# One chunk's similarities added into a copy of A, half of the last product in split form, and a finish in halves

## The edit

One chunk of A2 is formed: its part of A is copied in HBM during the first pass, GpSimd adds its 2,048 similarities (16 indirect transfers with addition) to the copy during the search, and the last pass reads that chunk, now the last in order, from the copy. Its gather is left out. Of the 48 blocks of the last pass, 24 go as three products of rounded (float32r) parts instead of one float32 product; ScalarE writes the rounded part of A both to SBUF and, a quarter block at a time, to PSUM, from where VectorE subtracts it. The features are split likewise. The last search group is finished in two halves, its scaling moves from GpSimd to ScalarE, and the loads of the last pass after the first four wait until these features are stored. VectorE weighs and sums the gathered rows, and TensorE adds the sum to the product in its PSUM bank by a matmul with the identity. The small steps by which GpSimd numbers the candidates are separated by semaphores instead of drains, and the feature table in HBM is laid out by partition. The diff's core:

```diff
-STREAM_BANKS = 3
-TURN_FIRST = 13
-TURN_STEP = 6
+ADDED = 1
+FINISH = ((0, 11), (1, 18), (2, 25), (3, 32), (4, 38), (5, 45), (7, 48), (6, 50))
+SPLIT_FROM, SPLIT_STEP, SPLIT_ALL = 4, 2, 44
+NEAR_STEP = 2
+COPY_FROM, COPY_STEP = 25, 2
+ADD_LATER = 3
...
+    LAST_ORDER = [(m + ADDED) % CHUNKS for m in range(CHUNKS)]
+    THIRD = [(c, g) for c in LAST_ORDER[EARLY:] for g in range(GROUPS)]
+    NEARS = CHUNKS - ADDED
...
+    SPLIT3 = [e for e in range(SPLIT_FROM, len(THIRD)) if (e - SPLIT_FROM) % SPLIT_STEP == 0 or e >= SPLIT_ALL]
+    split3 = {THIRD_AT + e: m for m, e in enumerate(SPLIT3)}
+    split.update({n: m + len(split) for n, m in split3.items()})
...
+        def bank_of(m):
+            return (0, 1, 5, 6)[m % YS]
...
+                    if before in split3:
+                        sp.wait_ge(lo3_ready, (split3[before] + 1) * K)
+                    elif before >= THIRD_AT or (before < SECOND_AT and not twice[before]):
                         sp.wait_ge(pe_blocks, before + 1)
...
-                sp.dma_start(slot(n).rearrange("p k n -> p (k n)"), at_d[r, s]).then_inc(load_done[n % SLOTS], DMA)
+                plus = n >= THIRD_AT and r < ADDED
+                if plus and s == 0:
+                    sp.wait_ge(added[r], K * NEAR * DMA)
+                of = sum_blocks if plus else at_d
+                sp.dma_start(slot(n).rearrange("p k n -> p (k n)"), of[r, s]).then_inc(load_done[n % SLOTS], DMA)
+
+            def copy(m):
+
+                c, g = divmod(m, GROUPS)
+                sp.dma_start(sum_blocks[c, g], at_d[c, g]).then_inc(copied[c], DMA)
...
+            copies = 0
             for n in range(GROUPS // 2, THIRD_AT + SLOTS):
                 load(n)
+                if n >= COPY_FROM and (n - COPY_FROM) % COPY_STEP == 0 and copies < ADDED * GROUPS:
+                    copy(copies)
+                    copies += 1
...
+            sp.wait_ge(u_last, 2 * DMA)
...
+                elif n >= THIRD_AT:
+                    pe.wait_ge(lo3_ready, (split3[n] + 1) * K)
...
+            def fold(m, k):
+
+                pe.wait_ge(near_ready, m * K + k + 1)
+                return nc.tensor.matmul(psum[:, bank_of(m), cut(k)], near_sum[:, m % 2, k, :], ident[:, :],
+                                        start=False, stop=True, skip_group_check=True)
...
+                if n in split3:
+                    in_parts(n, ((bank_of(m), u_hi_at, u_lo_at, g == 0, g == GROUPS - 1),))
+                else:
+                    plain(n, h1, bank_of(m), g == 0, g == GROUPS - 1)
+                for f, (at_place, after) in enumerate(FINISH[:LAST]):
+                    if e + 1 == after and at_place < NEARS:
+                        fold_chunk(at_place)
+                    if e + 1 == after + 2:
+                        weigh_chunk(f)
+            weigh_chunk(LAST - 1)
+            pe.wait_ge(w3_used, done3(LAST - 2))
+            for part, ks in enumerate(PARTS):
+                for k in ks:
+                    last = fold(FINISH[LAST][0], k)
+                last.then_inc(folded, 1)
+                pe.wait_ge(prod_ready, done3(LAST, part))
+                if part == 1:
+                    pe.wait_ge(w3_used, done3(LAST - 1))
+                for k in ks:
+                    last = weigh(LAST, k, part)
+                last.then_inc(w3_ready, 1)
 
...
+            def last_similarities(h):
+
+                two = slice(2 * h, 2 * h + 2)
+                act.wait_ge(dist_ready, GROUPS + h)
+                nc.scalar.activation(tiles(sim, GROUPS - 1)[:, two], dist[:, two, :], ACT.Exp, scale=-0.5).then_inc(sim_ready, 1)
+
+            def last_scaled(h):
+                act.wait_ge(d2_ready, GROUPS + h)
+                t = TILES - K + 2 * h
+                for at in (t, t + 1):
+                    last = nc.scalar.activation(h1[:, at, :], h1[:, at, :], ACT.Copy, scale=d2_col[:, at:at + 1])
+                last.then_inc(u_scaled, 1)
+                wait_apart(act, u_scaled, h + 1)
+                act.dma_start(u_tiles[:, t:t + 2, :], h1[:, t:t + 2, :]).then_inc(u_last, DMA)
...
+            def upper3(e):
+
+                n = THIRD_AT + e
+                upper(n)
+                for k in range(K):
+                    part = split3[n] * K + k
+                    if part >= 2:
+                        act.wait_ge(lo3_ready, part - 1)
+                    nc.scalar.activation(psum[:, UPPER_BANKS[part % 2], :].bitcast(F32R), slot(n)[:, k, :], ACT.Copy).then_inc(hi_kept, 1)
+
...
+            def keep(f):
+
+                m = FINISH[f][0]
+                if m < NEARS:
+                    act.wait_ge(folded, folds(f))
+                else:
+                    act.wait_ge(pe_blocks, THIRD_AT + (m - EARLY + 1) * GROUPS)
+                if f >= 2:
+                    act.wait_ge(w3_ready, done3(f - 2))
+                nc.scalar.activation(prod3(f)[:, :], psum[:, bank_of(m), :], ACT.Copy).then_inc(prod_ready, 1)
...
+                if i == GROUPS - 1:
+                    dve.drain()
+                    distances(slice(0, 2))
+                    map_near(slice(ADDED * K, TILES - K))
                 whole_row(i * K + 3)
+                if i == GROUPS - 1:
+                    last_degrees(0)
                 candidates(i * K + 2)
                 dve.drain()
+                distances(slice(2, K) if i == GROUPS - 1 else slice(0, K))
...
+            def lower_u(i):
+
+                dve.wait_ge(u_hi_ready, i + 1)
+                nc.vector.tensor_tensor(tiles(u_lo, i), tiles(h1, i), tiles(u_hi, i).bitcast(F32), ALU.subtract).then_inc(u_ready, 1)
+
+            def lower3(e):
+
+                n = THIRD_AT + e
+                for k in range(K):
+                    part = split3[n] * K + k
+                    dve.wait_ge(hi_kept, part + 1)
+                    nc.vector.tensor_tensor(a_parts(n)[1][:, k, :], slot(n)[:, k, :], psum[:, UPPER_BANKS[part % 2], :],
+                                            ALU.subtract).then_inc(lo3_ready, 1)
...
-            def near_sums(c):
-
-                dve.wait_ge(rows_scaled, c * K + K)
-                if c >= 2:
-                    dve.wait_ge(near_psum, c)
-                rows_at = gathered[c % ROW_SLOTS][:, :, :].rearrange("p (k j) f -> p k j f", k=K)
-                nc.vector.tensor_tensor(rows_at[:, :, 0:2], rows_at[:, :, 0:2], rows_at[:, :, 2:4], ALU.add)
-                dve.drain()
-                nc.vector.tensor_tensor(near_sum[:, c % 2], rows_at[:, :, 0], rows_at[:, :, 1], ALU.add).then_inc(near_ready, 1)
...
+            def near_rows(m, k):
+
+                at = m % ROW_SLOTS
+                dve.wait_ge(rows_in[at][k], (m // ROW_SLOTS + 1) * NEAR * DMA)
+                if k == 0 and m >= 2:
+                    dve.wait_ge(folded, m - 1)
+                total = near_sum[:, m % 2, k, :]
+
+                def weight(j):
+                    return sim[:, LAST_ORDER[m] * K + k, j:j + 1]
+
+                nc.vector.tensor_scalar(total, gathered[at][:, k * NEAR, :], weight(0), None, ALU.mult)
+                for j in range(1, NEAR):
+                    dve.drain()
+                    last = nc.vector.scalar_tensor_tensor(out=total, in0=gathered[at][:, k * NEAR + j, :], scalar=weight(j),
+                                                          in1=total, op0=ALU.mult, op1=ALU.add)
+                last.then_inc(near_ready, 1)
...
+            def add_similarities(first, count):
+
+                for n in range(max(first, 0), min(first + count, ADDED * K * NEAR)):
+                    t, j = divmod(n, NEAR)
+                    nc.gpsimd.indirect_dma_start(
+                        out=sum_d, out_offset=bass.IndirectOffsetOnAxis(ap=place[:, t, j:j + 1], axis=0),
+                        in_=sim[:, t, j:j + 1], in_offset=None, compute_op=ALU.add).then_inc(added[t // K], DMA)
...
+                if 1 <= i <= ADDED:
+                    places(i - 1)
+                    pool.wait_ge(copied[i - 1], GROUPS * DMA)
+                add_similarities(ADD_LATER * (i - 1), ADD_LATER)
+            for h in range(2):
+                two = slice(2 * h, 2 * h + 2)
+                pool.wait_ge(dist_wanted, GROUPS + h)
+                nc.gpsimd.tensor_tensor(dist[:, two, :], dist_in[:, two, :], half[:, two, :], ALU.pow).then_inc(dist_ready, 1)
+                pool.wait_ge(deg2_wanted, GROUPS + h)
+                nc.gpsimd.tensor_tensor(tiles(d2_col, GROUPS - 1)[:, two], sim_deg[:, two], neg_half[:, two],
+                                        ALU.pow).then_inc(d2_ready, 1)
+
...
+            pool.wait_ge(u_stored, (GROUPS - 1) * DMA)
+            pool.wait_ge(u_last, 2 * DMA)
+            def gather(m, at):
...
+                pool.wait_ge(near_mapped, 1 if LAST_ORDER[m] < CHUNKS - 1 else 2)
+                if m >= ROW_SLOTS:
+                    pool.wait_ge(near_ready, (m - ROW_SLOTS + 1) * K)
...
+            for m in range(NEARS):
+                gather(m, m % ROW_SLOTS)
```

(229 more changed lines are left out.)

131 lines of the change are left out of this document (64 added, 67 removed).

## The program it belongs to

```python
def _L0_gnn_ref(t, x, A, alpha, W, b):       # first layer: A' = alpha*A + (1-alpha)*I
    out_degree = A_prime.sum(axis=1)
    x = inv_deg[:, None] * A_prime @ x
    return relu(x @ W.T + b)

def _L1_gnn_ref(x, A, W1, b1, W2, b2, sigma, k):
    def _lap_mul(A, x):
        d = 1.0 / jnp.sqrt(jnp.sum(A, axis=-1))
        return d[:, None] * (A @ (d[:, None] * x))
    z = leaky_relu(_lap_mul(A, x) @ W1 + b1, 0.1)
    d2 = max(sq[:, None] + sq[None, :] - 2.0 * (z @ z.T), 0)
    S = exp(-sqrt(d2 + 1e-10) / (2.0 * sigma))
    S = where(ranks < k, S, 0.0)             # the k = 4 largest of each row
    A2 = S + A
    return _lap_mul(A2, x) @ W2 + b2

h = max(layernorm(x), 0);  x = x + _L0_gnn_ref(..., h, adj, ...)
h = max(layernorm(x), 0);  x = x + _L1_gnn_ref(h, adj, ...)      # x: 4096 x 128, adj: 4096 x 4096, float32
```

## Where the time went without the edit

| what | value |
|---|---|
| time, median of 3 executions | 904.49 us (900.59 to 906.26) |
| profiled execution: its own time, and its span | 904.8 us, 902.7 us |
| busy in the span: TensorE / VectorE / ScalarE / GpSimd | 850.4 / 664.9 / 477.3 / 308.3 us |
| HBM read and written | 185.01 MB and 37.75 MB, 247 GB/s over the span |
| ring loads of A (all passes) | 148 of 1,024 KB |
| indirect gathers of feature rows | 128, 965 ns of GpSimd each |
| one chunk's product kept / rows scaled / sums / product added | 582 / 389 x 16 / 1233 and 692 / 691 ns |
| SyncE's load issues waiting for TensorE's blocks, from 700 to 903 us | 149.8 us in 44 waits |

### Profiler output for the unedited kernel

How to read it: one execution, slowest core, us unless ns; L and a number is a source line. 1 busy time by engine, 2 the same in 40 slices (tenths; PEclk the granted TensorE clock), 3 DMA queues, 4 the chain that set the end, 5 groups by cost and what they waited for, 6 DMA issues and landing times. The chain is left out here.

```text
span 902.7 us, 9251 instructions
## 1 busy us (share of the span) xinstructions
PE 850.4 (94%) x3077; PEld 554.8 (61%) x3077; DVE 664.9 (74%) x746; ACT 477.3 (53%) x663; POOL 308.3 (34%) x403
## 2 busy tenths in 40 slices
PE   5999999999999978999798899999999999999994
PEld 2445656767777756777566667777776444444442
DVE  6799999999999977899569989999999401122112
ACT  4321241343424365787699999999996022222222
POOL 2100000020101010000413564565456377777773
PEclk9999999999999999999999999999999999999996
DMA  9876766656463776877842557677776979999982
GB/s 332 304 291 231 279 219 231 224 196 247 146 257 113 263 276 253 331 303 289 290 167 102 202 149 242 201 245 203 237 221 204 312 254 345 337 360 342 347 291 61
DMA packets 55662, 223.36 MB, mean 247 GB/s; under 512 B 7616, under 2 KB 16704, under 8 KB 36672
## 3 DMA queue, kind: packets, MB, share of 16 engines
q1 hardware_dynamic: 43456, 207.63, 64.8%
q0 software_dynamic: 6784, 12.60, 5.0%
q10 hardware_dynamic: 5376, 2.56, 1.0%
HBM read 185.01 MB, written 37.75 MB: 247 GB/s over the span
## 5 line engine op out<-in xcount | busy, mean ns | idle before, releaser
L673 ACT ACTIVATE a_hi<-ring 128x2048 fp32r<-128x2048 f32 x64 | 122.2, 1913 | 130.3 <-PE psum L436 72.7
L415 PE MATMUL psum<-ring,h 128*128 128x512 f32 x384 | 167.1, 592 | 0.0
L892 DVE TENSOR_TENSOR a_lo<-ring,a_hi 128x2048 fp32r<-128x2048 f32 x64 | 146.0, 2286 | 13.9 <-ACT a_hi L673 13.5
L748 ACT ACTIVATE rows<-psum,neg_sq 128x1024 f32<-128x1024 f32 x128 | 139.1, 1102 | 2.0 <-PE psum L536 1.6
L1319 POOL DMA_INDIRECT gathered<-scaled_features,idx_now x128 | 123.6, 965 | 43.8 <-issue 37.5
L886 DVE TENSOR_TENSOR acc<-acc,ring 128x2048 f32<-128x2048 f32 x56 | 131.2, 2343 | 5.2
L415 PE MATMUL psum<-ring,feat_a 128*128 128x512 f32 x288 | 129.0, 600 | 0.0
L415 PEld LDWEIGHTS psum<-ring,h 128*128 128x128 f32 x384 | 72.0, 190 | 86.1 <-issue 86.1
L1221 POOL TENSOR_TENSOR pow_out<-pow_in,neg_half 128x8 f32<-128x8 f32 x8 | 19.0, 2375 | 264.2 <-DVE pow_in L944 264.2
L427 PE MATMUL psum<-a_hi,feat_b_hi 128*128 128x512 f32 x256 | 104.7, 409 | 4.5 <-ACT a_hi L673 2.3
L756 ACT ACTIVATE psum<-z_half 128x1024 f32<-128x1024 f32 x96 | 98.7, 1029 | 13.9 <-PE psum L548 2.5
(11 more groups left out here) (147 smaller groups left out, 1109.8 us busy)
## 6 DMA issues: line engine op xcount, KB each, us to landing
ring<-in_at SPq DMA_DIRECT2D x148, 1024.0 KB, 4.9
early_tiles<-in_at SPq DMA_DIRECT2D x32, 512.0 KB, 5.7
rows_a<-rows SPq DMA_DIRECT2D x32, 512.0 KB
rows_b<-rows SPq DMA_DIRECT2D x32, 512.0 KB, 3.1
x_sb<-in_x SPq DMA_DIRECT2D x8, 256.0 KB, 8.0
scaled_features<-h POOLq DMA_DIRECT2D x8, 256.0 KB, 5.1
gathered<-scaled_features,idx_now POOLq DMA_INDIRECT x128, 5.1
out<-out_sb ACTq DMA_DIRECT2D x8, 256.0 KB, 6.0
```

Source lines behind the costliest of these rows:

```text
L415: last = nc.tensor.matmul(psum[:, bank, :], feat[:, s * K + k, :], slot(n)[:, k, :], start=(first and k == 0), stop=(final and k == K - 1))
L673: nc.scalar.activation(a_parts2[0][:, m % 2], slot(n), ACT.Copy).then_inc(hi_ready, 1)
L748: nc.scalar.activation(rows[t % ROW_SLOTS][:, q * 2 * CHUNK:(q + 1) * 2 * CHUNK], pair_banks(at), ACT.Identity, scale=2.0, bias=neg_sq[:, ...
L892: return nc.vector.tensor_tensor(a_parts2[1][:, m % 2], slot(n), a_parts2[0][:, m % 2].bitcast(F32), ALU.subtract)
```

## Forecast, written ahead of the run

The prediction took the DMA engines as the bound: loads released about 717 us need 160 us and land near 877, and about 10 us for a last split block, its rounding and finish give 887 us, 874 to 902 in 8 of 10 cases.

## Measured

New time over old: 1.0043, so close to no change.

The changed kernel takes 907.98 us (median of 16 executions, 901.76 to 915.31) where the kernel before took 903.32 us in the same rounds: a ratio of 1.0043, 95% interval 1.0025 to 1.0061. It is 0.4% slower. The profiled execution has a span of 907.4 us.

A forecast was written before the change was run, and what follows sets the result against it.

The forecast's parts named there:

- three streams: In the last pass: gather ending near 867 us, TensorE near 869 or 873, loads last near 877.
- A split block: On TensorE in the last pass: 2.8 us, 0.7 less than a plain block; 24 save about 16 us.
- The copy and the added similarities: In stages where loads and GpSimd have room: forecast to cost nothing.
- its term: GpSimd's gather: 16 transfers fewer, about 21 us, and a start perhaps 3 us sooner, ending near 867 us.
- The strongest way to the slower side: VectorE slows GpSimd's descriptors: 1.65 us per gather, 112 end at 903, time 911 us; slower was given 0.07.
- the bound passes to the DMA engines: Last pass: 55.5 MB at 348 GB/s, 160 us from about 717, so the last load lands near 877 us.
- a last split block, its rounding and a shorter finish: Behind the last load's landing: together about 10 us, giving 887 us.
- three waits for the first split blocks: TensorE's stream in the last pass: a stall of 4 us for the later loads, ending at 873 instead of 869.
- about 4 us: ScalarE's time per split block: 1.91 us rounding plus an estimated 2 us of PSUM writes, within 6.2 us per pair.

## Looking back

### Why the prediction was wrong

It forecast 887 us from three streams: the gather and TensorE's work become shorter, the loads hardly, so that the loads end last, at 877 us, with 10 us behind them. The kernel took 908 us.

**The main cause.** Blocks of A land too late for a stream that takes every second one in split form, and a block that lands late holds up three engines in turn: ScalarE rounds it on landing, VectorE subtracts, the sums of gathered rows queue behind that subtraction, and TensorE stands at its fold, the matmul that adds the gathered sum, although the next products could go. With only half of each block loaded and nothing else changed, the kernel took 893.4 us, 1.3% faster than the one before instead of 0.4% slower, and TensorE's waits at the folds fell from 11.7 to 2.9 us. VectorE's sums moved one block earlier in its order gave 901.1 us with whole loads, and 892.5 us, nothing more, with halved ones. With all blocks plain the kernel took 898.5 us.

**The terms that held.** A split block takes 2.8 us and a plain one 3.43 us (forecast 2.8 and 3.46): a pair starts every 6.2 us (749.60 to 755.80 us). The copy and the added similarities, with all else that changed ahead of the last pass, cost next to nothing: that pass begins at 705.2 us, before at 704.6. The gather did better than its term: started at 715.4 us, done by about 860, forecast 867. The strongest way to the slower side, GpSimd's gathers stretched to 1.65 us by VectorE, gave 911 us, near the measured time, but did not happen: a gather takes 950 ns and they start 1.25 us apart while VectorE is busy for 23 to 25 of 40 us.

**The step that failed** is the sum behind "the bound passes to the DMA engines": the loads were let run without a pause from about 717 to 877 us, and 10 us were put behind them for a last split block, its rounding and a shorter finish. Both terms were too small. The first is short by 6 us: the loads were released at 714.6 us and went on to 883, 169 us instead of 160, because slots are freed by TensorE and VectorE. While those wait, loads wait too, and from 740 to 860 us the DMA share is 0.80 to 0.94 instead of the 0.97 that was assumed. The second is short by 14 us: behind the last landing lie 24 us, a wait at a fold and three split blocks (12.8 us to 896.0), then the finish alone, 11.4 us. The stretch in which the loads end, in the changed kernel (busy us of TensorE, its weight loads, VectorE, ScalarE and GpSimd, then granted clock, DMA share and GB/s):

```profile
883.00:884.00 1.00, 0.00 (x0) 0.00 (x0) 0.85 (x4) 1.00 (x1) 0.00 (x0) 1.00 0.24 98
```

With VectorE's sums placed one block earlier in its order the share rose to 0.98 to 0.99 from 780 to 860 us and the loads ended near 872 us, ahead of the forecast; yet that kernel took 901.1 us, with 25 us of its profiled span behind the last landing. In every kernel measured here, the one before too, these were 20 to 26 us. So an earlier end of the loads alone would not have given 887 us.

**Where the 20 us are.** From 705.2 us TensorE had 167 us of work to the last block (24 x 3.43 + 24 x 2.79 = 149.3, early tiles 6.9, twelve folds and weight products of 0.89 each 10.7), which would end at 872 us. This is the other side of the same 20 us: TensorE ended at 896.0, and 10.0 us of the difference went in the four waits of the folds, 6.2 us in three waits for the first split blocks (forecast 4), about 5 us in matmuls at the slow rate, 0.43 instead of 0.23 us apart (1.5 at the early tiles, 2.4 and 1.3 at the split blocks behind two folds); some 3 us are not assigned. The forecast also left out that a fold by an identity matmul takes 0.89 us where the transposes took 0.44, 3 us over seven chunks.

**The finish.** The forecast let ScalarE and VectorE prepare a split block within the 6.2 us that TensorE takes for it and a plain one, and gave ScalarE about 4 us, which nearly held. But the last four blocks are all split, with no plain one between them. With the sums one block earlier, where ScalarE takes these four blocks one behind the other, its roundings start 4.3 to 4.8 us apart, against 2.8 us that TensorE needs:

```profile
865.31 0.38 ACTq L964 DMA_DIRECT2D out<-out_sb  x1
865.79 1.91 ACT L779 ACTIVATE a_hi<-ring 128x2048 fp32r<-128x2048 f32 x1 [3.75 <-DVE out_sb L1396]
...
870.08 1.90 ACT L779 ACTIVATE a_hi<-ring 128x2048 fp32r<-128x2048 f32 x1
...
874.35 1.90 ACT L779 ACTIVATE a_hi<-ring 128x2048 fp32r<-128x2048 f32 x1
```

The first line is one more cost of order, on the chain that ended last in that kernel: ScalarE issues a chunk's store ahead of the next rounding, and the 3.75 us are put down to its wait for VectorE's output. No run moved that store.

The Trainium skill, page "PSUM — Partial Sum Buffer", section "Engine vs sequencer instructions", says that VectorE's and ScalarE's queues are strictly first in, first out, and that TensorE's matmuls start in program order. The trace agrees for VectorE: a sum whose rows had been gathered from 790.8 to 794.6 us stood behind a subtraction until 832.6 us.

**Left open.** Whether the loads are late by the DMA engines' rate or by the time in flight with four slots is not separated, since half loads shorten both; the changed kernel's DMA share was 0.80 from 740 to 780 us, and 0.99 from 820 to 860 us with the sums one block earlier. A fifth slot, ScalarE's stores behind its roundings, and plain blocks at the end were not tried.

### What to carry to other kernels

A faster form of the work on one engine asks for its data sooner: set the new time of a block beside the loads' rate before counting the gain, and when both come close, expect blocks to land just in time. Then every engine that takes part in a block's preparation holds up whatever is queued behind it; put work whose data are long there ahead of what waits for a landing. A path made shorter (here the gather, whose last transfer was issued 34 us sooner) gives nothing until the next bound is moved too. And what lies behind the last load is a term of its own: read it from the trace (here 20 to 26 us), do not guess it.

### What the runs showed of the hardware

After TensorE's wait of 3.45 us at 831 us, eight rounded matmuls started 0.43 us apart instead of 0.23, and the granted clock of that stretch is 0.91: in part the lower of the two levels, 1.2 instead of 2.4 GHz. With the sums one block earlier, and no such wait, the clock of the same stretch is 1.00. After the wait of 2.81 us at 781 us the matmuls kept their 0.23 us.

With the sums one block earlier, loads, gathers and stores together reached 374 GB/s from 820 to 860 us at a DMA share of 0.99. The Trainium skill, page "DMA: Bandwidth & Descriptors", section "Where 436 GB/s comes from", puts the limit of transfers from HBM at about 358 GB/s for a core, half of the 716 GB/s of a stack. The measurement on this one core is 4% above that, and decides.

GpSimd's gathers were not slowed by VectorE's sums, which read two operands from SBUF: 950 ns each, against 965 ns before.
